# FFN: middle expert scaled on ScalarE, second biases ahead of the down result, second slot reordered, gate and up loaded from ScalarE's queue

### What does this kernel compute?

```python
def _expert_outputs(h, w1, b1, w2, b2):
    pre = jnp.einsum('bsd,edf->ebsf', h, w1) + b1[:, None, None, :]
    act = jnp.stack([jnp.tanh(pre[0]), jax.nn.gelu(pre[1], approximate=False), jax.nn.silu(pre[2])])
    return jnp.einsum('ebsf,efd->ebsd', act, w2) + b2[:, None, None, :]
...
top_val, top_idx = jax.lax.top_k(gate_scores, TOP_K)                  # TOP_K = 2
top_val = top_val / (jnp.sum(top_val, axis=-1, keepdims=True) + 1e-08)
...
for i in range(TOP_K):
    j = top_idx[:, 0, i]                                              # of the first token
    moe_out = moe_out + top_val[..., i:i + 1] * expert_out[j, batch_idx]
...
x = x + attention(layernorm(x)); x = x + ffn(layernorm(x))
x = x + gated_mlp(layernorm(x)); x = x + ffn(layernorm(x))
```

### What does the change do?

`functions` (ScalarE) writes the gelu candidate first, then the other one, and for every tile but tile 0 multiplies the gelu by `coef_mid` itself; `mix` (VectorE) scales only tile 0. In a pass, `functions` and `mix` of the second slot now stand ahead of the turned rows `hT`. The three second biases are added to `x` ahead of the down result for all tiles, where only tile 7 was done so; in the passes that split gate weights they stand behind the gate's low parts. The later router weights move between those biases and the add. The down product takes all three products of slot 0 and then those of slot 1. ScalarE's queue issues the loads of the gate and up weights, and the gate's high copies are made two in each of two passes.

```diff
 # ScalarE
+            def functions(ffn, route, n, s):
                 need(act, ffn.pre, n, s + 1)
+                need(act, ffn.mix, n - 1, (1, 3)[s])
                 x = ps[:, 2 * (n % 2) + s, :]
+                scaled = funs[:, s, 1 - s, :]
+                nc.scalar.activation(scaled, x, ACT.Gelu).then_inc(ffn.fun.sem, 1)
+                done = 2 if n == 0 else 1
                 if s == 0:
-                    nc.scalar.activation(funs[:, 0, 0, :], x, ACT.Tanh).then_inc(ffn.fun.sem, 1)
-                    nc.scalar.activation(funs[:, 0, 1, :], x, ACT.Gelu).then_inc(ffn.fun.sem, 1)
+                    nc.scalar.activation(funs[:, 0, 0, :], x, ACT.Tanh).then_inc(ffn.fun.sem, done)
...
+                if n >= 1:
+                    need(act, ffn.fun, n, 3 * s + 1)
+                    need(act, route.groups[0 if n < GROUPS[0][1] * TB else 1].coef, 0, 1)
+                    nc.scalar.mul(scaled, scaled, coef_mid[:, s, n:n + 1]).then_inc(ffn.fun.sem, 1)
...
+            def act_high(ffn, m, s):
+                need(act, ffn.y_ps, m - 1, 1)
+                need(act, ffn.aT_ps, m, s + 1)
...
             def to_mlp(n):
                 if n == T:
+                    need(act, ffn1.pre, T - 1, 2)
+                    load_wide(act, w_up, wu_raw, wu_end_raw, wu_here)
                     for row in range(2):
                         need(act, ffn1.hT_ps, T - 2 + row, 1)
                         normal_row(norm3, row, mlp.row)
                     act.wait_ge(wg_here, 32)
-                    for c in range(KC):
-                        nc.scalar.copy(wg_hi[:, c], wg_raw[:, c]).then_inc(wg_high, 1)
+                    gate_high((0, 1))
                 elif n == T + 1:
...
+                    gate_high((2, 3))
...
             need(act, y_ps, B - 1, TB)
+            load_wide(act, w_gate, wg_raw, wg_end_raw, wg_here)
             second_weights(w2_first, 0, FIRST_W2[1:])
 # VectorE: mix() loses its tensor_scalar for n >= 1
...
-            def finish(ffn, route, n, after):
+            def finish(ffn, n, after):
                 x = x_sb[:, n, :]
                 need(dve, ffn.y_ps, n, 1)
-                if n == T - 1:
-                    need(dve, ffn.b2_add, n, E)
+                need(dve, ffn.b2_add, n, E)
                 nc.vector.tensor_tensor(x, ps[:, Y_BANK, :], x, ALU.add).then_inc(ffn.y_add.sem, 1)
-                if n < T - 1:
-                    second_bias(ffn, route, n)
...
             def ffn_dve(ffn, route, after, weights, rest, ending):
...
+                        act_low(ffn, n - 2, 0)
+                        act_low(ffn, n - 2, 1)
+                    if n <= T:
+                        mix(ffn, route, n - 1, 1)
                     if 1 < n < T:
                         ffn_low(ffn, n, HT_BANK)
-                    if n <= T:
-                        mix(ffn, route, n - 1, 1)
...
                     if n >= T:
                         ending(n)
                     if n >= 2:
-                        if n == T + 1:
-                            second_bias(ffn, route, T - 1)
-                        finish(ffn, route, n - 2, after)
+                        second_bias(ffn, route, n - 2)
+                    if n == 4:
+                        router.weights()
+                        router.middle_weights()
+                    if n >= 2:
+                        finish(ffn, n - 2, after)
 # TensorE, ffn_back, tiles 1 to 7
                     for s in range(2):
-                        products += [(s, ffn.aT, aT_hi, high), (s, ffn.aT, aT_hi, low)]
-                    products += [(s, ffn.aT_low, aT_lo, high) for s in range(2)]
+                        products += [(s, ffn.aT, aT_hi, high), (s, ffn.aT, aT_hi, low), (s, ffn.aT_low, aT_lo, high)]
```

More of the change, by code:

```diff
@@ L487, in build @@
         ffn1 = FFNSignals(row=sig("ffn_row", 1), hT_ps=sig("ffn_hT_ps", 1), hT=sig("ffn_hT", 1),
-                          hT_low=sig("ffn_hT_low", 1), pre=sig("ffn_pre", 2), fun=sig("ffn_fun", 4),
-                          mix=sig("ffn_mix", 5), aT_ps=sig("ffn_aT_ps", 2), aT=sig("ffn_aT", 2),
+                          hT_low=sig("ffn_hT_low", 1), pre=sig("ffn_pre", 2), fun=sig("ffn_fun", 6),
+                          mix=sig("ffn_mix", 3), aT_ps=sig("ffn_aT_ps", 2),
+                          aT=sig("ffn_aT", 2),
                           aT_low=sig("ffn_aT_low", 2), y_ps=sig("ffn_y_ps", 1), y_add=sig("ffn_y_add", 1),
@@ L499, in build @@
                          y_ps=sig("mlp_y_ps", 1), y_add=sig("mlp_y_add", 1))
-        gate_in, b2_here = sem("gate_in"), sem("b2_here")
+        gate_in, b2_here, first_scaled = sem("gate_in"), sem("b2_here"), sem("first_scaled")
         w1_here, w2_here = ([sig(f"{n}_here{e}", 16) for e in range(E)] for n in ("w1", "w2"))
@@ L552, in send_maximum, with load_wide @@
             eng.dma_start(qst[SROWS + m:SROWS + m + 1, :, :], nmaxT[m * H:(m + 1) * H, :]).then_inc(nm_in.sem, 16)
+        def load_wide(eng, w_in, main, end, here):
+            w = w_in.rearrange("(c p) n -> p c n", p=P)
+            eng.dma_start(main[:, :, :], w[:, :, 0:IM]).then_inc(here, 16)
+            eng.dma_start(end[:, :, :], w[:, :, IM:I]).then_inc(here, 16)
         def row_banks(b):
@@ L616, in load_second_bias @@
                              b2_in.rearrange("e n -> (e n)").partition_broadcast(P)).then_inc(b2_here, 16)
[L618 to L621, removed]
             write_cuts(0, 0)
@@ L645, in _ @@
             load_experts(w2_in, w2_first[0], w2_here, FIRST_W2)
[L647 to L650, removed]
             need(sp, ffn1.y_ps, T - 1, 1)
@@ L662, in _ @@
             for n in range(T):
-                need(sp, ffn2.b2_add, n, E)
                 need(sp, ffn2.y_add, n, 1)
@@ L891, in ffn_turned @@
                                ).then_inc(ffn.hT.sem, 1)
-            def functions(ffn, n, s):
+            def functions(ffn, route, n, s):
                 need(act, ffn.pre, n, s + 1)
-                need(act, ffn.mix, n - 1, (2, 5)[s])
+                need(act, ffn.mix, n - 1, (1, 3)[s])
                 x = ps[:, 2 * (n % 2) + s, :]
+                scaled = funs[:, s, 1 - s, :]
+                nc.scalar.activation(scaled, x, ACT.Gelu).then_inc(ffn.fun.sem, 1)
+                done = 2 if n == 0 else 1
                 if s == 0:
-                    nc.scalar.activation(funs[:, 0, 0, :], x, ACT.Tanh).then_inc(ffn.fun.sem, 1)
-                    nc.scalar.activation(funs[:, 0, 1, :], x, ACT.Gelu).then_inc(ffn.fun.sem, 1)
-                else:
-                    nc.scalar.activation(funs[:, 1, 0, :], x, ACT.Gelu).then_inc(ffn.fun.sem, 1)
-                    nc.scalar.activation(funs[:, 1, 1, :], x, ACT.Tanh, scale=0.5).then_inc(ffn.fun.sem, 1)
+                    nc.scalar.activation(funs[:, 0, 0, :], x, ACT.Tanh).then_inc(ffn.fun.sem, done)
+                else:
+                    nc.scalar.activation(funs[:, 1, 1, :], x, ACT.Tanh, scale=0.5).then_inc(ffn.fun.sem, done)
+                if n >= 1:
+                    need(act, ffn.fun, n, 3 * s + 1)
+                    need(act, route.groups[0 if n < GROUPS[0][1] * TB else 1].coef, 0, 1)
+                    nc.scalar.mul(scaled, scaled, coef_mid[:, s, n:n + 1]).then_inc(ffn.fun.sem, 1)
             def route_exp(group, first_batch, last_batch):
@@ L952, in _ @@
             turned_heads(B - 1)
+            def act_high(ffn, m, s):
+                need(act, ffn.y_ps, m - 1, 1)
+                need(act, ffn.aT_ps, m, s + 1)
+                nc.scalar.copy(aT_hi[:, s, :, :], ps[:, AT_BANK[s], :].rearrange("p (c t) -> p c t", c=KC)
+                               ).then_inc(ffn.aT.sem, 1)
             def ffn_act(ffn, norm, route, ending):
@@ L956, in ffn_act @@
                     if n >= 2:
[L957 to L960, removed]
+                        act_high(ffn, n - 2, 0)
+                        act_high(ffn, n - 2, 1)
+                    if n <= T:
+                        functions(ffn, route, n - 1, 1)
                     if 1 < n < T:
                         ffn_turned(ffn, n, HT_BANK)
-                    if n <= T:
-                        functions(ffn, n - 1, 1)
                     if n + 2 < T:
@@ L970, in ffn_act @@
                     if n < T:
-                        functions(ffn, n, 0)
+                        functions(ffn, route, n, 0)
                     if n == 3:
@@ L974, in ffn_act, with gate_high @@
                     ending(n)
+            def gate_high(cs):
+                for c in cs:
+                    nc.scalar.copy(wg_hi[:, c], wg_raw[:, c]).then_inc(wg_high, 1)
             def to_mlp(n):
                 if n == T:
+                    need(act, ffn1.pre, T - 1, 2)
+                    load_wide(act, w_up, wu_raw, wu_end_raw, wu_here)
                     for row in range(2):
@@ L981, in to_mlp @@
                     act.wait_ge(wg_here, 32)
-                    for c in range(KC):
-                        nc.scalar.copy(wg_hi[:, c], wg_raw[:, c]).then_inc(wg_high, 1)
```

(57 more changed lines are left out.)

### What does the profiler show before the change?

One profiled execution on the slowest core, in us unless ns is written; L12 is line 12 of the kernel. 1 busy time (PEld: TensorE's weight loads), 2 busy tenths in 40 slices (PEclk: granted clock), 3 DMA queues, 4 the chain that ended last, 5 costly groups with the idle time before them and its releaser, 6 DMA issues.

```text
span 650.3 us, 11450 instructions
## 1 busy us (share of the span) xinstructions
PE 613.0 (94%) x4394; PEld 488.4 (75%) x4394; DVE 509.5 (78%) x948; ACT 343.5 (53%) x539; POOL 102.5 (16%) x185
## 2 busy tenths in 40 slices
PE   4979899999989899999999899999999999999997
PEld 4867678778767667877788677877878777788776
DVE  6858687688799899886798687787577899977656
ACT  4313744714734862433479997586484926353221
POOL 4411103104101041011042002110100330200000
PEclk9987999999989999999999999999999999999999
DMA  9395523424745140000261000000004123000000
GB/s 302 90 242 197 168 78 101 131 67 108 245 138 212 37 174 1 1 1 1 89 216 45 0 2 0 2 2 1 1 1 156 39 100 144 17 16 18 17 32 33
DMA packets 31936, 52.41 MB, mean 81 GB/s; under 512 B 3461, under 2 KB 17160, under 8 KB 30315
## 3 DMA queue, kind: packets, MB, share of 16 engines
q1 hardware_dynamic: 31306, 50.04, 24.0%
q10 hardware_dynamic: 576, 1.64, 1.1%
HBM read 43.07 MB, written 8.40 MB: 79 GB/s over the span
## 4 chain that ended last, share of the span: by engine, by line
PE 73%; DVE 15%; ACT 5%; issue 2%; DMA 2%; ACTq 1%; POOL 1%; SPq 0%; DVEq 0%
PE ps L2084 16%; PE ps L1963 13%; PE ps L1930 11%; PE ps L1798 4%; DVE nmax L1143 3%; PE ps L2162 3%; PE ps L1878 2%; PE ps L2150 2%; PE ps L1809 2%; PE ps L2151 2%; PE ps L2155 2%; PE ps L1868 2%; PE ps L1939 2%; ACT probsT L858 2%; DVE nmax L1140 2%
## 5 line engine op out<-in xcount | busy, mean ns | idle before, releaser
L898 ACT ACTIVATE funs<-ps 128x512 f32<-128x512 f32 x16 | 9.5, 597 | 89.7 <-PE ps L1932 79.5
L858 ACT ACTIVATE probsT<-ps 128x1536 f32<-128x1536 f32 x32 | 46.0, 1450 | 17.4 <-PE ps L1868 17.4
L723 POOL TENSOR_SCALAR ln_spread<-ln_moments 128x1 f32<-128x1 f32 x24 | 11.9, 497 | 255.2 <-DVE ln_moments L1204 255.0
L1210 DVE SCALAR_TENSOR_TENSOR junk<-x_sb,gate_row 128x512 f32<-128x512 f32 x48 | 43.8, 912 | 1.1
L1493 DVE SCALAR_TENSOR_TENSOR x_sb<-b_row,coef,x_sb 128x512 f32<-128x512 f32 x48 | 38.0, 792 | 1.8
L1143 DVE TENSOR_REDUCE nmax<-ps 128x4 f32<-128x1024 f32 x32 | 38.9, 1215 | 0.0
L1029 ACT ACTIVATE sign_junk<-mlp_size_next,minus_guess 128x1376 bf16<-128x1376 f32 x24 | 34.7, 1445 | 0.8
L716 POOL TENSOR_TENSOR parts<-resid,parts 128x512 bf16<-128x512 f32 x16 | 20.2, 1267 | 94.2 <-ACT parts L833 94.2
L1029 ACT ACTIVATE sign_junk<-mlp_size_main,minus_guess 128x1376 bf16<-128x1376 f32 x24 | 34.7, 1444 | 0.7
L959 ACT CAST aT_hi<-ps 128x512 fp32r<-128x512 f32 x32 | 17.2, 590 | 32.8 <-PE ps L1939 32.8
L1832 PE MATMUL ps<-kst,qst 110*128 110x256 bf16 x128 | 30.5, 317 | 0.0
(11 more groups left out here) (322 smaller groups left out, 1786.6 us busy)
## 6 DMA issues: line engine op xcount, KB each, us to landing
cuts<-parts SPq DMA_DIRECT2D x16, 384.0 KB, 2.8
qst<-cuts SPq DMA_DIRECT2D x48, 128.0 KB, 2.8
w_first_raw<-in_L_ffn_w SPq DMA_DIRECT2D x6, 1024.0 KB, 7.6
w_second_raw<-in_L_ffn_w SPq DMA_DIRECT2D x6, 1024.0 KB, 8.6
kst<-cuts SPq DMA_DIRECT2D x36, 128.0 KB, 2.7
wqkv_raw<-in_L_attn_a_w_attn SPq DMA_DIRECT2D x3, 1024.0 KB, 8.0
wdT<-in_L_attn_b_w_down SPq DMA_DIRECT2D x1, 2560.0 KB, 9.9
wg_raw<-in_L_attn_b_w_gate SPq DMA_DIRECT2D x1, 2048.0 KB, 7.8
```

The costliest lines, as they stand in the source:

```text
L858: nc.scalar.activation(probsT[:, g % 2, :].rearrange("p (k n) -> p k n", k=3), slot[g % 2], ACT.Exp).then_inc(exp_ok.sem, 1)
L1210: nc.vector.scalar_tensor_tensor(out=junk[:, :], in0=x_sb[:, t, :], scalar=1.0, in1=gate_v[:, 0:D, e], op0=ALU.mult, op1=ALU.mult, accum_o ...
```

### What were the times without the change?

| what | before |
|---|---|
| median of three runs | 652.8 us |
| the profiled execution: time, span | 652.02 us, 650.3 us |
| TensorE busy (matmul) | 613.0 us, 94% |
| VectorE busy | 509.5 us, 78% |
| ScalarE busy | 343.5 us, 53% |
| GpSimd busy | 102.5 us, 16% |
| mean granted TensorE clock | 0.984 |
| chain that ended last | TensorE 73%, VectorE 15%, ScalarE 5% |

### What did the forecast say?

TensorE was taken to pace both FFNs, with VectorE's order deciding where it delays TensorE. The sum was 652.8 + 3.5 - 1.0 + 1.1 = 656.4 us, range 653.8 to 658.6.

### What happened to the run time?

Slower: a run takes 0.64% more time than it did.

The changed kernel took 657.06 us, the median of 8 runs, against 653.17 us for the kernel before: ratio 1.0064, 95% interval 1.0046 to 1.0083. Executions in the chip's slow state are left out of every ratio: it is one, of 2074.78 us, among the seven of the kernel with the down product's old order alone. The profiled executions are 5.0 us apart (657.12 and 652.02 us; spans 655.3 and 650.3 us). VectorE's busy time fell from 509.5 to 495.4 us and ScalarE's rose from 343.5 to 359.8 us, as the edit says; neither number tells why the time went up.

A forecast was written before the change was run, and what follows sets the result against it.

The forecast's parts named there:

- The FFN bodies give back almost nothing: Inside both FFNs: TensorE sets the pace at about 13 us a tile, so fourteen multiplications leaving VectorE buy almost nothing.
- The first add behind the biases, +3.5 us: End of first FFN: biases ahead of tile 6's add and later low parts start the last down product 3.5 us late.
- ScalarE's path: Before the first gate copy: multiplication (about 0.6 us) and two transfer issues (up to 0.9) delay low parts; VectorE saves 0.5.
- The gate product follows directly, so nothing swallows the delay: After the first FFN's last down product: waits run on through ScalarE's threshold search, so the whole +3.5 us stays.
- The start of both FFNs, -1.0 us: Start of each FFN: one multiplication less ahead of VectorE's low part returns 0.5 us of TensorE's 0.75 us wait, twice.
- The reordered slots, +1.1 us: First FFN, tile 1: slot 0's low part, now third in line, comes late and leaves TensorE a 1.1 us wait.

### Why the time rose by 4.2 us, and why the prediction was right

The main cause of the measured rise is that at the end of the first FFN the three second biases of tile 6 (2.3 us on VectorE) were put between the low parts of the next block's gate weights and the add of tile 6's result, and the last down product waits for that add. With this one move made in the kernel before, it took 1.0031 times as long, 2.0 us more. That is about half of the 4.2 us. The rest is a longer path on ScalarE at the same place, a fall of TensorE's clock during the wait, and the down product's new order; they overlap, so the parts do not simply sum.

Some words for what follows. A tile has two slots, 0 and 1, for its two experts. A low part is what a tensor's high copy leaves of it; VectorE makes it, and the split products need it. The turning of a tile is the transposition of its activations by TensorE, ahead of its down product; it is a mark in all kernels here. The seam is the stretch from the turning of tile 6 in the first FFN to the MLP's first gate product: 15.03 us before and 19.31 us after.

**The FFN bodies give back almost nothing: right.** The prediction held that taking fourteen multiplications per FFN off VectorE is worth little, since TensorE sets the pace at about 13 us a tile. VectorE's busy time fell by 14.1 us in the whole program, and four steady tiles of the first FFN (turning of tile 2 to that of tile 6) took 52.22 us instead of 51.95.

**The first add behind the biases, +3.5 us: right in mechanism, wrong in the sum.** The last down product starts 11.51 us after the turning of tile 6, against 8.51 us: +3.0. It is made of gate low parts that start 1.0 us later and of an add that the biases push back by 2.4 us more, less 0.4 us, because in the kernel before the add had ended at 327.54 us and TensorE, still busy, started at 328.02. The prediction's own terms give 3.0 as well: it had the down product start at 330.0 us for the biases alone and the low parts 0.6 + 0.9 - 0.5 = 1.0 us later on ScalarE's account, which is 331.0 and not the 331.5 that it wrote.

**ScalarE's path: the right sum from wrong parts.** The prediction charged about 0.6 us for the multiplication and up to 0.9 us for the two transfer issues, and took off 0.5 us that VectorE saves. The first gate copy came 1.02 us later (5.00 against 3.98 us after the turning), and the low parts 0.99 us. But the issues cost 0.11 us, as with the up load back on SyncE's queue the copies still started at 4.89 us. The multiplication takes 0.73 us, and the next instruction starts 0.62 us after it does. Another 0.3 us stood already ahead of it, at the copies of tile 6's turned rows (1.30 us for two instead of 1.07); why is not known. And VectorE's saving did nothing here, as VectorE waited for the copies before (0.46 us) and waits longer now (1.50 us). That 1.0 us came out is luck.

**The clock: left out.** While TensorE waited 2.98 us, its granted clock fell: it was 0.54, the 1.2 GHz level with a little of the 2.4 GHz one, in the 3.3 us behind the wait, and the down product took 7.17 us instead of 5.73: +1.4 us that the sum had no term for. "TensorE: Matmul & The Clock Gate" of the Trainium skill, section "What's actually happening", says that the gate grants 1.2 or 2.4 GHz by how busy the array has been lately, and that the period over which it looks runs freely and does not start with the kernel. The traces fit both points without proving either: with twelve matmuls put into the wait the clock held, but with the up load alone back on SyncE's queue it held as well, through 2.87 us of idling. In how many executions the changed kernel pays this 1.4 us cannot be read from its one profile. An estimate from the stretches: with the seams of the two kernels whose clock held (17.79 and 17.92 us, +2.8 and +2.9), +0.74 for the first FFN's body and -0.43 for all behind the seam, the rise is 3.1 to 3.2 us; with the profiled seam (+4.28) it is 4.6 us. The measured 4.2 us lies between.

**"The gate product follows directly, so nothing swallows the delay": right.** From the first gate product to the end the two profiled executions took 315.76 and 315.33 us. The wait of the threshold search's first check, 1.6 us, stayed, and it came 28.29 and 28.24 us after that product.

**The start of both FFNs, -1.0 us: right.** The step from the turning of tile 0 to that of tile 1 took 13.57 us instead of 14.07 in the first FFN and 13.61 instead of 14.15 in the second, together -1.04. In the first the wait for VectorE's low part went from 0.75 to 0.22 us; in the second it went from 0.81 us to nothing, with a new one of 0.19 us for ScalarE's copy.

**The reordered slots, +1.1 us: right, at tile 1 of the first FFN.** The step from the turning of tile 1 to that of tile 2 took 14.82 us instead of 13.83: +0.99. The engine is shown idle for 0.59 us of it, but the groups of matmuls around the wait start 0.90 us later than in the usual rhythm. With the old product order put back alone this step took 13.86 us, and the kernel 1.0052 times the time of before instead of 1.0064.

**What the prediction did not see: the two orders hold each other.** With tile 6's add alone back ahead of its biases, the down product started after 0.54 us of idling, but then waited 1.77 us for slot 0's low part, which the new order uses in the third group of matmuls and which VectorE reaches only behind the biases. The kernel still took 1.0035 times the time of before. With the add and the product order both back it took 1.0022 times, 1.4 us more than before. There the gate's first low parts start 1.0 us later for ScalarE's later copies, and all that VectorE does behind them is 1.0 us later too. The last two low parts also take 3.40 us instead of 2.54: the first of them takes 2.27 us instead of 1.41, and TensorE waits 0.93 us. GpSimd works on the low part of a turned row at that moment, and its overlap with VectorE's instruction grew from 0.32 to 1.18 us, since ScalarE now makes two of the gate's copies (2.0 us) before it hands GpSimd its input. In the changed kernel the overlap is 1.10 us and the low part takes 2.18 us; with no overlap it takes 1.21 us. "SBUF — State Buffer" of the Trainium skill, section "SBUF: two separate sides", says that a VectorE operation with two SBUF inputs and a GpSimd one that reads SBUF shut each other out of a shared port pair, so that the one that starts second waits for the first to end. The trace agrees: the low part starts second in all three and lengthens by about the overlap (0.20, 0.97 and 1.06 us), while GpSimd's instruction keeps its 1.28 to 1.30 us.

So the forecast was near for reasons that were partly right. Its three places of loss and gain were the ones that moved, with +3.0, -1.04 and +0.99 us; the 0.5 us too much in its sum happened to stand for part of the clock's 1.4 us.

Still open: how often the clock falls; what ScalarE's multiplication and the gate's copies in two passes cost each by itself, as no run takes back only one of them; and why the steady tiles are 0.07 us each longer.

### What carries over to other kernels?

Moving work ahead of a step in the slack of a steady loop can be nearly free in the loop (0.07 us a tile here) and dear in its last passes, where the same engine also prepares the next stage. Read those passes by themselves, and ask for each instruction moved which add, copy or bank release now stands behind it. When one order is undone and the wait only moves to the next operand, undo the partner too before judging either. When a change gives TensorE a new wait, reckon with its clock too: here 2.98 us of waiting cost another 1.4 us in the profiled execution, and 2.87 us cost nothing more in another kernel's.

### What did the runs show of the hardware?

- TensorE's granted clock was 0.54 for 3.3 us after 2.98 us of idling in two kernels, and 1.00 after 2.87 us and after 2.05 us in two others. It also fell (0.79 for 2.6 us, then 0.62 for 3.0 us) after 0.54 and 1.77 us of idling with eight matmuls between. The length of an idle time alone does not tell whether it falls.
- Two DMA issues of 0.38 and 0.53 us on ScalarE's queue delayed its copies behind them by 0.11 us; a multiplication of 0.73 us ran beside them.
- A VectorE subtraction 128x1024 of two SBUF tensors took 1.21 us alone, and 1.41, 2.18 and 2.27 us where it started 0.32, 1.10 and 1.18 us before the end of a GpSimd subtraction of two SBUF tensors, which kept its 1.28 to 1.30 us.
- A wait of 0.59 us between two groups of four matmuls put the groups behind it back by 0.90 us.
- Scaling 128x512 in place took ScalarE 0.72 to 0.76 us and VectorE 0.48 to 0.49 us.
